# The second norm of a graph network's nodes: a diagonal matrix on TensorE in place of ScalarE's pass, and VectorE's steps in another order

## Chip, cores and metric

The kernel runs on one core of a Trainium2 chip. The metric is device time in microseconds, the median of the runs shown. The profiled execution is a single run of its own, with its own time.

## What is computed

The reference takes 50,000 nodes with 128 features, normalizes them, runs an attention layer over 50,000 edges, a batch norm, a two-layer perceptron and a second batch norm, adds the input, and then runs a convolution over the same edges. What matters here is the step from the perceptron's output `z` to the convolution's input:

```python
h = _batchnorm(h, bn2_g, bn2_b)          # over all nodes: (z - mean) / sqrt(var + eps) * gamma + beta, per feature
x = x + h                                 # x2, one row for each node
h = jnp.maximum(_layernorm(x, axis=-1), 0.0)          # over the 128 features of each node
g = h * (out_deg ** (-0.5))[:, None]      # what the edges of the convolution gather
```

Once mean and variance over all nodes are known, the batch norm is one scale and one shift for each of the 128 features.

## The kernel before

The work goes in stages with a barrier of all engines between them: prepare, edges, residual (`b_` in the names of the trace), perceptron (`c_`), second norm (`d_`, `normed_stage`), convolution (`e_`) and output (`f_`). The change is in `normed_stage`, L1440 to L1626, and in the four lines of `output_stage` that read two of its results.

`normed_stage` works on 98 groups: 97 of 512 nodes (4 tiles of 128 rows) and a last one of 336. The values `z` come with features on the partitions, as 128x512 blocks. The first 42 groups (`KEPT`) lie in SBUF in the tile `resident`, and x2 is written back there; from group 42 on a block is loaded from HBM into `d_zT`, and x2 goes to `d_x` and is stored to HBM. For both kinds, the input rows are loaded into `d_xg`, and the result is stored from `d_g`. All rings have 6 slots.

For one group the steps are:

1. ScalarE, `normed` (L1525): the batch norm of the block, scale and shift for each partition, into `d_zn` (L1534).
2. TensorE, `turn` (L1613): four transposes into one of two PSUM banks (L1621). It waits for `d_zn` and for VectorE's reading of that bank two groups ago.
3. VectorE, `residual` (L1569): the bank plus `d_xg` gives x2 (L1581); it waits for that, four BATCH_NORM_STATS2 (L1588), it waits for those, four aggregations into `d_mv` (L1593).
4. ScalarE, `norm_scale` (L1537): logarithm of the four variances (L1540), a wait for it, and an exponential (L1543): `d_rstd`, one over the deviation.
5. VectorE, `constants` (L1596): four small operations on 128x4 values. L1600 gives the shift, L1603 the scale times the degree's factor, L1605 a copy of the scale for the output stage, L1607, after a wait for L1600, the shift times the degree's factor (`d_gshift`).
6. ScalarE, `scaled_rows` (L1546): four activations with Relu, one for each tile, with these constants (L1555), into `d_g`.

Each engine gets its program from `walk`, which takes a list of pairs (lag, step) and writes, for unit u, each step of the list in turn, for the group u less its lag. The order of that list is the order of the instructions on an engine, and nothing on an engine overtakes:

```python
for lag, fn in stages:
    at = u - lag
    if 0 <= at <= units:
        fn(Step(eng, at, at // ring, at % ring, at % 2, at == units, sizes, ring, at < keep))
...
walk(act, NG, RING, [(0, normed), (3, scaled_rows), (2, norm_scale)], NODE_SIZES, KEPT)
walk(dve, NG, RING, [(2, constants), (0, residual)], NODE_SIZES, KEPT)
walk(pe, NG, RING, [(0, turn)], NODE_SIZES)
```

With `keep`, most units are in two hardware loops of six units a turn, one for kept groups and one for the others, and the units at the beginning, between the loops and at the end are written out. `unrolled=True` writes all of them out.

SyncE issues the stage's transfers. In unit u it issues the loads of group u (`load`, L1490 and L1493; after group u-6 has left the slots) and then the stores of group u-5 (L1499 and L1502; the one of `d_g` waits for ScalarE's `scaled_rows` of that group). GpSimd scatters the order of the edges meanwhile (L1632), 391 instructions in all, the last 141 of them in this stage. ScalarE and VectorE also turn the two tables of degrees into factors at the beginning of the stage (L1519, L1522, L1566).

Of the kernel before, what the change touches and what calls it, by code (L numbers as in the profile page):

```python
# [28 lines left out]
ALU = mybir.AluOpType  # L29
# [3 lines left out]
P = 128  # L33
N = 50000
D = 128
# [8 lines left out]
NG = 97  # L44
# [143 lines left out]

def group_rows(t, s):

    return t[s.index, :, 0:s.width] if s.tail else t[bass.ds(s.index, 1), :, :].rearrange("a p n -> p (a n)")
# [51 lines left out]
def build(nc, x, src, dst, edge_attr, Wq, Wk, We, Wv, bn1_g, bn1_b, W1, b1, W2, b2, bn2_g, bn2_b,  # L243
          W_self, W_inter, out):
    ctx = ExitStack()
    with ctx:
# [31 lines left out]
        k["scale2"] = sb("scale2", [P, NC])  # L278
        k["shift2"] = sb("shift2", [P, NC])
# [1160 lines left out]
def normed_stage(nc, k, x):  # L1440

    ctx = Stage(nc)
    with ctx:
# [3 lines left out]
        def sem(name):  # L1447
# [6 lines left out]
        zn = sb("zn", [P, R, 512])  # L1454
# [5 lines left out]
        rstd = sb("rstd", [P, R, 4])  # L1460
        gscale = sb("gscale", [P, R, 4])
        gshift = sb("gshift", [P, R, 4])
# [6 lines left out]
        zn_ready, turned, x2_ready, stats_ready, mv_ready = (  # L1469
            sem("zn_ready"), sem("turned"), sem("x2_ready"), sem("stats_ready"), sem("mv_ready"))  # L1470
# [9 lines left out]
        with nc.Block() as block:  # L1480
            @block.sync
            def _(sp):
                def load(s):
                    w = s.width
                    free = s.ago(R)
                    if not s.kept:
                        if s.had(R):
                            sp.wait_ge(zn_ready, free)
                        of = group_rows(k["zT"], s)
                        sp.dma_start(zT[:, s.slot, 0:w], of).then_inc(z_landed[s.slot], 16)  # L1490
                    if s.had(R):
# [22 lines left out]
            def _(act):  # L1514
# [8 lines left out]
                act.wait_ge(sems[4], 1)  # L1523

                def normed(s):  # L1525
                    w = s.width
                    if not s.kept:
                        act.wait_ge(z_landed[s.slot], s.moved())
                    if s.had(R):
                        act.wait_ge(turned, s.ago(R))  # L1530
                    if s.kept:
                        act.sem_inc(act_held, 1)
                    of = resident_cols(k, s) if s.kept else zT[:, s.slot, 0:w]
                    act.activation(zn[:, s.slot, 0:w], of, ACT.Identity,  # L1534
                                   bias=tiles[4][:, :], scale=tiles[3][:, :]).then_inc(zn_ready, 1)

                def norm_scale(s):  # L1537
                    r, n = s.rows, s.tiles
                    act.wait_ge(mv_ready, s.done)
                    act.activation(lnvar[0:r, s.slot, 0:n], mv[0:r, s.slot, 0:n, 1], ACT.Ln,  # L1540
                                   bias=k["eps"][0:r, :]).then_inc(ln_ready, 1)
                    act.wait_ge(ln_ready, s.done)
                    act.activation(rstd[0:r, s.slot, 0:n], lnvar[0:r, s.slot, 0:n], ACT.Exp, scale=-0.5)\  # L1543
                        .then_inc(rstd_ready, 1)

                def scaled_rows(s):  # L1546
# [7 lines left out]
                    for j in range(n):  # L1554
                        last = act.activation(g[0:r, s.slot, j, :], of[:, j, :], ACT.Relu,  # L1555
                                              bias=gshift[0:r, s.slot, j:j + 1],
                                              scale=gscale[0:r, s.slot, j:j + 1])
                    last.then_inc(g_ready, 1)

                walk(act, NG, RING, [(0, normed), (3, scaled_rows), (2, norm_scale)], NODE_SIZES, KEPT)  # L1560

            @block.vector
            def _(dve):
                norm_constants(k, None, dve, k["bn2"], k["g2"], k["be2"], tiles, sems)[1]()
                for t, rs, cs in deg_parts:
                    dve.tensor_scalar(t[rs, cs], t[rs, cs], 1.0, None, ALU.max).then_inc(deg_clipped, 1)  # L1566
                dve.wait_ge(deg_ready, 4)

                def residual(s):  # L1569
# [8 lines left out]
                    if s.kept:  # L1578
# [4 lines left out]
                                      xg[0:r, s.slot, 0:n, :], ALU.add).then_inc(x2_ready, 1)  # L1583
                    dve.wait_ge(x2_ready, s.done)
                    if s.kept:
                        dve.sem_inc(held, 1)
                    for j in range(n):
                        last = dve.bn_stats(stat[0:r, s.slot, j, :], to[:, j, :])  # L1588
                    last.then_inc(stats_ready, 1)
                    dve.wait_ge(stats_ready, s.done)  # L1590
# [5 lines left out]
                def constants(s):  # L1596

                    r, n = s.rows, s.tiles
                    dve.wait_ge(rstd_ready, s.done)
                    dve.scalar_tensor_tensor(cols(k["shift2"], s, 4), mv[0:r, s.slot, 0:n, 0], -1.0,  # L1600
                                             rstd[0:r, s.slot, 0:n], ALU.mult, ALU.mult)\
                        .then_inc(shift_ready, 1)
                    dve.tensor_tensor(gscale[0:r, s.slot, 0:n], rstd[0:r, s.slot, 0:n], cols(out_deg, s, 4),  # L1603
                                      ALU.mult)
                    dve.tensor_copy(cols(k["scale2"], s, 4), rstd[0:r, s.slot, 0:n])  # L1605
                    dve.wait_ge(shift_ready, s.done)
                    dve.tensor_tensor(gshift[0:r, s.slot, 0:n], cols(k["shift2"], s, 4), cols(out_deg, s, 4),  # L1607
                                      ALU.mult).then_inc(gshift_ready, 1)

                walk(dve, NG, RING, [(2, constants), (0, residual)], NODE_SIZES, KEPT)  # L1610

            @block.tensor
            def _(pe):  # L1613
                def turn(s):
                    r = s.rows
                    pe.wait_ge(zn_ready, s.done)
                    if s.had(2):

                        pe.wait_ge(x2_ready, s.ago(2))
                    for j in range(s.tiles):  # L1620
                        last = pe.transpose(banks[s.bank][0:r, j * D:(j + 1) * D],  # L1621
                                            zn[:, s.slot, j * r:(j + 1) * r], k["ident"][:, :])
                    last.then_inc(turned, 1)

                walk(pe, NG, RING, [(0, turn)], NODE_SIZES)
# [141 lines left out]
def output_stage(nc, k, out):  # L1767
# [4 lines left out]
    with ctx:  # L1772
# [26 lines left out]
        with nc.Block() as block:  # L1799
# [37 lines left out]
            def _(act):  # L1837
                def norm(s):
# [9 lines left out]
                    for j in range(n):  # L1848
                        t = s.index * 4 + j
                        sc, sh = (v[0:r, t:t + 1] if s.tail else v[0:r, bass.ds(t, 1)]  # L1850
                                  for v in (k["scale2"], k["shift2"]))
# [105 lines left out]
```

## Time and profile before

| what | value |
|---|---|
| median of 3 runs | 3592.93 us (3592.79 to 3594.76) |
| profiled execution, its own time | 3589.25 us |
| its span | 3587.5 us |
| mean granted TensorE clock, share of full | 0.858 |
| busy: TensorE, VectorE, ScalarE, GpSimd | 70%, 68%, 52%, 66% of the span |

The shares are over stages with different limits, so they say little on one stage. The page's 40 slices of the span are 90 us each; the second norm, 2464 to 2755 us, lies in slices 28 to 31, where ScalarE reads 5, 9, 9 and 6 tenths and TensorE 6, 3, 3 and 4.

### The profile page before, as it was taken

Reading aid. Unit: us, or ns where it says so; the run is one execution under the profiler, and the core shown is the slowest. Engines: PE = TensorE matmul, PEld = TensorE weight load, DVE = VectorE, ACT = ScalarE, POOL = GpSimd, SP = SyncE. Lnnn points to the kernel's source line nnn. Section 1 sums busy time; section 2 is a strip of 40 time slices with the busy share of each in tenths; the row PEclk is TensorE's granted clock in tenths of the full one; section 3 lists DMA queues with packets and bytes.
Section 4 is the critical chain, followed back from the end, with each engine's and each line's share of the span. In section 5 each row is a group of like instructions: output and inputs, shape, how many; then the busy total and the mean of one; then the engine's idle time right before and its main releaser. Section 6 shows DMA issues by size and latency. Waiting matters only on the chain. (4 is left out here: it accounts for less than half of the span.)

```text
span 3587.5 us, 66537 instructions
## 1 busy us (share of the span) xinstructions
PE 2506.2 (70%) x14109; PEld 1930.6 (54%) x14109; DVE 2456.0 (68%) x9937; ACT 1881.1 (52%) x5510; POOL 2382.3 (66%) x2165
## 2 busy tenths in 40 slices
PE   4566666666666666666666989996334777887898
PEld 3455544545554554454456964443222665777888
DVE  9666666666666666666665656666886445567998
ACT  0455555555555555555552334445996012446887
POOL 0577777777777777777774557775731777774343
PEclk9888888888888888888887999997555799999999
DMA  8244444444444444444446950344697223344576
GB/s 334 71 90 90 90 87 86 89 89 90 90 91 88 89 90 89 90 90 87 88 86 204 367 207 1 109 154 147 200 372 261 65 83 104 124 139 144 174 251 222
DMA packets 316343, 486.40 MB, mean 136 GB/s; under 512 B 61963, under 2 KB 138923, under 8 KB 312727
## 3 DMA queue, kind: packets, MB, share of 16 engines
q1 hardware_dynamic: 193364, 350.90, 28.9%
q0 software_dynamic: 106336, 106.13, 16.5%
q10 hardware_dynamic: 16354, 26.27, 2.0%
q8 instruction: 92, 1.51, 0.2%
q14 instruction: 197, 1.61, 0.1%
HBM read 278.83 MB, written 204.24 MB: 135 GB/s over the span
## 5 line engine op out<-in xcount | busy, mean ns | idle before, releaser
L694 POOL DMA_INDIRECT rows_in<-in_x_dram,ends x782 | 768.6, 983 | 345.8 <-issue 237.2
L700 POOL DMA_INDIRECT table<-group,target x391 | 631.5, 1615 | 156.0 <-issue 119.2
L1761 PE MATMUL bank<-e_g,e_hot 128*128 x2344 | 395.0, 318 | 124.1 <-DVE e_hot L1722 109.6
L1632 POOL DMA_INDIRECT order<-pair,order_at x391 | 375.7, 961 | 154.7 <-issue 130.6
L1702 POOL DMA_INDIRECT e_g<-g,e_order x391 | 374.6, 958 | 122.0 <-issue 106.4
L1761 PEld LDWEIGHTS bank<-e_g,e_hot 128*128 128x128 f32 x2344 | 334.2, 209 | 185.0 <-issue 165.5
L1722 DVE TENSOR_SCALAR e_hot<-e_wide,e_key,block_base 128x256 f32<-128x256 f32 x586 | 258.7, 443 | 244.1 <-SPq L1685 96.2
L956 ACT ACTIVATE h<-rows_in,negmean 128x128 f32<-128x128 f32 (+1 forms) x782 | 249.8, 390 | 288.7 <-DVE negmean L747 285.2
L1080 PE MATMUL bank<-message,same 128*128 128x144 f32 (+1 forms) x782 | 190.6, 380 | 239.4 <-issue 119.7
L1063 PE MATMUL bank<-Wkv,hT 128*128 128x256 f32 (+1 forms) x782 | 293.3, 461 | 77.3 <-ACT hT L983 77.3
L1099 PE MATMUL bank<-base_high,ident_h 128*128 128x196 f16 x391 | 114.7, 293 | 318.1 <-DVE chosen L839 311.6
L763 DVE TENSOR_TENSOR same<-bank,dst_f 128x256 f32<-128x256 f32 x196 | 83.0, 424 | 353.0 <-PE bank L1043 327.2
L1080 PEld LDWEIGHTS bank<-message,same 128*128 128x128 f32 (+1 forms) x782 | 141.9, 245 | 283.9 <-issue 143.4
L736 DVE BATCH_NORM_STATS2 stat<-rows_in 128x6 f32<-128x128 f32 (+1 forms) x782 | 170.1, 280 | 160.8 <-DMA rows_in<-in_x_dram,ends 159.9
L1099 PEld LDWEIGHTS bank<-base_high,ident_h 128*128 128x128 f16 x391 | 43.2, 110 | 409.6 <-DVE chosen L839 380.3
L1831 POOL TENSOR_TENSOR f_total<-f_hs,f_h 128x512 f32<-128x512 f32 x98 | 124.9, 1274 | 200.9 <-DVE f_hs L1875 200.9
L1739 ACT ACTIVATE e_acc<-bank 128x256 f32<-128x256 f32 x196 | 75.2, 384 | 348.5 <-PE bank L1761 345.1
L1621 PE MATMUL bank<-ident,d_zn 128*128 128x128 f32 x392 | 108.8, 434 | 175.5 <-ACT d_zn L1534 175.2
L1063 PEld LDWEIGHTS bank<-Wkv,hT 128*128 128x128 f32 (+1 forms) x782 | 137.6, 221 | 136.2 <-ACT hT L983 136.2
L1421 PE MATMUL bank<-c_y,W 128*128 128x512 f32 x392 | 186.4, 599 | 8.4 <-ACT c_y L1368 8.4
L1621 PEld LDWEIGHTS bank<-ident,d_zn 128*128 128x128 f32 x392 | 70.1, 216 | 214.3 <-ACT d_zn L1534 148.9
L948 ACT ACTIVATE q<-bank 128x256 f32<-128x256 f32 x196 | 75.2, 384 | 209.1 <-PE bank L1067 209.1
(229 smaller groups left out, 7535.9 us busy)
## 6 DMA issues: line engine op xcount, KB each, us to landing
table<-a_zeros SPq DMA_DIRECT2D x26, 1084.5 KB
b_acc<-table SPq DMA_DIRECT2D x97, 288.0 KB
attr<-in_edge_attr_dram SPq DMA_DIRECT2D x195, 128.0 KB, 2.1
xn<-in_x_dram SPq DMA_DIRECT2D x97, 256.0 KB
h_nodes<-hn SPq DMA_DIRECT2D x97, 256.0 KB
b_h<-h_nodes SPq DMA_DIRECT2D x97, 256.0 KB
d_xg<-in_x_dram SPq DMA_DIRECT2D x97, 256.0 KB
g<-d_g SPq DMA_DIRECT2D x97, 256.0 KB, 3.9
```

Source lines behind the costliest of these rows:

```text
L694: pool.indirect_dma_start(rows_in[0:s.rows, s.slot, j, end, :], None, x, bass.IndirectOffsetOnAxis(ends[0:s.rows, 2 * s.index + j, end:end ...
L700: pool.indirect_dma_start(table, bass.IndirectOffsetOnAxis(target[0:s.rows, 2 * s.index + j:2 * s.index + j + 1], 0), group[0:s.rows, s.sl ...
L736: last = dve.bn_stats(stat[0:s.rows, s.slot, a, :], rows_in[0:s.rows, s.slot, a // 2, a % 2, :])
L956: last = act.activation(h[0:r, s.slot, a, :], rows_in[0:r, s.slot, a // 2, a % 2, :], ACT.Relu, bias=negmean[0:r, s.slot, a:a + 1])
L1063: pe.matmul(kv[s.slot][0:r, j, :, :].rearrange("p a f -> p (a f)"), hT[:, s.slot, 2 * j, 0:r], k["Wkv"][:, :], start=True, stop=True)
L1080: last = pe.matmul(grp[0:r, j, :], same[0:r, s.slot, j, 0:r], message[0:r, s.slot, j, :], start=True, stop=True)
L1421: last = pe.matmul(up[s.bank][c][:, 0:w], k["W1"][:, c * D:(c + 1) * D], y[:, s.slot, 0:w], start=True, stop=True)
L1621: last = pe.transpose(banks[s.bank][0:r, j * D:(j + 1) * D], zn[:, s.slot, j * r:(j + 1) * r], k["ident"][:, :])
L1632: pool.indirect_dma_start(k["order"], bass.IndirectOffsetOnAxis(k["order_at"][0:r, t:t + 1], 0), k["pair"][0:r, t, :], None).then_inc(stor ...
L1702: pool.indirect_dma_start(g[0:r, t % GR, :], None, k["g"], bass.IndirectOffsetOnAxis(order[0:r, t, 0:1], 0)).then_inc(landed[t % GR], 16)
L1722: dve.tensor_scalar(hot[:, i % HR, :], wide[:, :], key[:, bass.ds(tile, 1)], k["block_base"][:, i:i + 1], ALU.subtract, ALU.is_equal)\
L1761: last = pe.matmul(spans[:, bass.ds(bank + 4 * c, 4), :].rearrange("p a n -> p (a n)"), hot[:, i % HR, c * P:(c + 1) * P], rows, start=Fal ...
```

## The change

The batch norm's scale becomes a diagonal matrix, the identity times the scale (`scale_diag`, made once by VectorE). TensorE now takes the raw block of `z` as the stationary operand and multiplies it with that matrix, which turns and scales in one; a second matmul into the same place of the bank, the shift broadcast over the rows times the identity, adds the shift. ScalarE's `normed` and the tile `d_zn` go away. VectorE's four small operations become two: `shift` writes beside the scale in a joint tile `norm2`, into which ScalarE's exponential has written the scale, and `weighted` multiplies both with the degree's factor in one operation. VectorE's list has five steps with lags 0, 1, 3, 0 and 3. TensorE's walk is written out in full. The output stage reads its scale and shift from `norm2`.

```diff
+def norm_cols(t, s, first, last):
+
+    if s.tail:
+        return t[0:s.rows, s.index, first:last, :]
+    return t[:, bass.ds(s.index, 1), first:last, :].rearrange("p a c j -> p (a c) j")
...
-        k["scale2"] = sb("scale2", [P, NC])
-        k["shift2"] = sb("shift2", [P, NC])
+        k["norm2"] = sb("norm2", [P, NG + 1, 2, 4])
...
-        zn = sb("zn", [P, R, 512])
+        scale_diag = sb("scale_diag", [P, P])
...
-                            sp.wait_ge(zn_ready, free)
+                            sp.wait_ge(turned, free)
...
-                act.wait_ge(sems[4], 1)
-
-                def normed(s):
...
-                    act.activation(zn[:, s.slot, 0:w], of, ACT.Identity,
-                                   bias=tiles[4][:, :], scale=tiles[3][:, :]).then_inc(zn_ready, 1)
-
...
-                    act.activation(rstd[0:r, s.slot, 0:n], lnvar[0:r, s.slot, 0:n], ACT.Exp, scale=-0.5)\
-                        .then_inc(rstd_ready, 1)
+                    act.activation(norm_cols(k["norm2"], s, 0, 1), lnvar[0:r, s.slot, 0:n].unsqueeze(1), ACT.Exp,
+                                   scale=-0.5).then_inc(rstd_ready, 1)
...
-                walk(act, NG, RING, [(0, normed), (3, scaled_rows), (2, norm_scale)], NODE_SIZES, KEPT)
+                walk(act, NG, RING, [(3, scaled_rows), (2, norm_scale)], NODE_SIZES, KEPT)
...
+                dve.wait_ge(sems[4], 1)
+                dve.tensor_scalar(scale_diag[:, :], k["ident"][:, :], tiles[3][:, :], None, ALU.mult)\
+                    .then_inc(diag_ready, 1)
...
+                def stats(s):
...
                     for j in range(n):
-                        last = dve.bn_stats(stat[0:r, s.slot, j, :], to[:, j, :])
+                        last = dve.bn_stats(stat[0:r, s.slot, j, :], of[:, j, :])
                     last.then_inc(stats_ready, 1)
+
+                def mean_var(s):
...
-                def constants(s):
-
+                def shift(s):
                     r, n = s.rows, s.tiles
                     dve.wait_ge(rstd_ready, s.done)
-                    dve.scalar_tensor_tensor(cols(k["shift2"], s, 4), mv[0:r, s.slot, 0:n, 0], -1.0,
-                                             rstd[0:r, s.slot, 0:n], ALU.mult, ALU.mult)\
+                    dve.scalar_tensor_tensor(norm_cols(k["norm2"], s, 1, 2), mv[0:r, s.slot, 0:n, 0].unsqueeze(1),
+                                             -1.0, norm_cols(k["norm2"], s, 0, 1), ALU.mult, ALU.mult)\
                         .then_inc(shift_ready, 1)
-                    dve.tensor_tensor(gscale[0:r, s.slot, 0:n], rstd[0:r, s.slot, 0:n], cols(out_deg, s, 4),
-                                      ALU.mult)
-                    dve.tensor_copy(cols(k["scale2"], s, 4), rstd[0:r, s.slot, 0:n])
+
+                def weighted(s):
+                    r, n = s.rows, s.tiles
                     dve.wait_ge(shift_ready, s.done)
-                    dve.tensor_tensor(gshift[0:r, s.slot, 0:n], cols(k["shift2"], s, 4), cols(out_deg, s, 4),
-                                      ALU.mult).then_inc(gshift_ready, 1)
-
-                walk(dve, NG, RING, [(2, constants), (0, residual)], NODE_SIZES, KEPT)
+                    if s.had(R):
+                        dve.wait_ge(g_ready, s.ago(R))
+                    dve.tensor_tensor(gnorm[0:r, s.slot, :, :], norm_cols(k["norm2"], s, 0, 2),
+                                      cols(out_deg, s, 4).unsqueeze(1).broadcast_to([r, 2, 4]), ALU.mult)\
+                        .then_inc(gshift_ready, 1)
+
+                walk(dve, NG, RING, [(0, residual), (1, mean_var), (3, shift), (0, stats), (3, weighted)],
+                     NODE_SIZES, KEPT)
...
-                    pe.wait_ge(zn_ready, s.done)
+                    if not s.kept:
+                        pe.wait_ge(z_landed[s.slot], s.moved())
...
-                        last = pe.transpose(banks[s.bank][0:r, j * D:(j + 1) * D],
-                                            zn[:, s.slot, j * r:(j + 1) * r], k["ident"][:, :])
+                        to = banks[s.bank][0:r, j * D:(j + 1) * D]
+                        pe.matmul(to, of[:, j * r:(j + 1) * r], scale_diag[:, :], start=True, stop=False)
+                        last = pe.matmul(to, tiles[4][:, 0:1].broadcast_to([P, r]), k["ident"][:, :], start=False,
+                                         stop=True)
                     last.then_inc(turned, 1)
 
-                walk(pe, NG, RING, [(0, turn)], NODE_SIZES)
+                walk(pe, NG, RING, [(0, turn)], NODE_SIZES, KEPT, unrolled=True)
```

## Rows read from the trace of the kernel before

**Rows 1.** Busy time by stretch: us, each engine's busy us (instructions), clock, DMA share, GB/s.

```profile
2540.00:2560.00 20.00, 7.75 (x28) 5.01 (x28) 16.30 (x90) 19.12 (x49) 15.13 (x17) 0.50 0.54 176
2660.00:2680.00 20.00, 8.12 (x30) 5.35 (x31) 16.86 (x92) 19.48 (x52) 0.00 (x0) 0.50 1.03 378
```

**Rows 2.** Waits from 2500 to 2580 us: total, times, longest.

```profile
PE bank L1621 <- ACT d_zn L1534: 50.5, 28, 2.1
...
ACT d_g L1555 <- DVE d_gshift L1607: 0.2, 1, 0.2
```

**Rows 3.** Timeline of ScalarE, kept groups, inside a loop: start, us.

```profile
2541.13 1.65 ACT L1555 ACTIVATE d_g<-resident,d_gshift,d_gscale 128x128 f32 x4
2542.68 0.28 ACT L1540 ACTIVATE d_lnvar<-d_mv,eps 128x4 f32<-128x4 f32 x1
2543.00 0.20 ACT L1543 ACTIVATE d_rstd<-d_lnvar 128x4 f32<-128x4 f32 x1
2543.18 0.81 ACT L1534 ACTIVATE d_zn<-resident,d_bn_shift,d_bn_scale 128x512 f32 x1
2543.94 1.65 ACT L1555 ACTIVATE d_g<-resident,d_gshift,d_gscale 128x128 f32 x4
```

**Rows 4.** Timeline of VectorE in the same turn.

```profile
2542.05 0.88 DVE L1588 BATCH_NORM_STATS2 d_stat<-resident 128x6 f32 x4
2543.07 0.38 DVE L1593 BATCH_NORM_AGGREGATE d_mv<-d_stat 128x2 f32<-128x6 f32 x4
2543.36 0.14 DVE L1600 SCALAR_TENSOR_TENSOR shift<-d_mv,d_rstd 128x4 f32 x1
...
2543.64 0.16 DVE L1607 TENSOR_TENSOR d_gshift<-shift,out_deg 128x4 f32 x1
```

**Rows 5.** Instructions on the tile d_stat: count, duration min/median/max in ns, first and last start.

```profile
L1588 DVE BATCH_NORM_STATS2 d_stat<-resident x168: 274/278/296, 2474.0 to 2591.2; 128x6 f32 x120, 128x6 f32<-128x128 f32 x48
```

**Rows 6.** Timeline in the second loop; in brackets idle time ahead and its releaser.

```profile
2641.30 0.20 ACT L1543 ACTIVATE d_rstd<-d_lnvar 128x4 f32<-128x4 f32 x1
2641.64 0.16 DVE L1600 SCALAR_TENSOR_TENSOR shift<-d_mv,d_rstd 128x4 f32 x1 [0.17 <-ACT d_rstd L1543]
2641.75 0.16 DVE L1603 TENSOR_TENSOR d_gscale<-d_rstd,out_deg 128x4 f32<-128x4 f32 x1
...
2642.29 0.69 DVE L1581 TENSOR_TENSOR d_x<-bank,d_xg 128x512 f32<-128x512 f32 x1 [0.20 <-issue]
```

**Rows 7.** Timeline at the stage's end, where the units are written out.

```profile
2747.72 0.20 ACT L1543 ACTIVATE d_rstd<-d_lnvar 128x4 f32<-128x4 f32 x1
...
2747.95 0.16 DVE L1600 SCALAR_TENSOR_TENSOR shift<-d_mv,d_rstd 128x4 f32<-128x4 f32 x1
...
2748.18 0.16 DVE L1607 TENSOR_TENSOR d_gshift<-shift,out_deg 128x4 f32<-128x4 f32 x1
2748.37 1.65 ACT L1555 ACTIVATE d_g<-d_x,d_gshift,d_gscale 128x128 f32<-128x128 f32 x4 [0.45 <-DVE d_gshift L1607]
...
2750.88 1.65 ACT L1555 ACTIVATE d_g<-d_x,d_gshift,d_gscale 84x128 f32<-84x128 f32 x4 [0.44 <-DVE d_gshift L1607]
```

**Rows 8.** Instructions that write the tile d_g: duration in ns, first and last start.

```profile
L1555 ACT ACTIVATE d_g<-d_x,d_gshift,d_gscale x224: 477/479/497, 2598.0 to 2752.1; 128x128 f32<-128x128 f32 x110, 84x128 f32<-84x128 f32 x2
L1555 ACT ACTIVATE d_g<-resident,d_gshift,d_gscale x168: 477/479/496, 2477.9 to 2596.4; 128x128 f32 x120, 128x128 f32<-128x128 f32 x48
```

**Rows 9.** Timeline of TensorE for one group, between the rows 3 and 4.

```profile
2541.32 1.11 PE L1621 MATMUL bank<-ident,d_zn 128*128 128x128 f32 x4 [1.77 <-ACT d_zn L1534]
```

**Rows 10.** Busy time by stretch, as rows 1: residual stage, then convolution.

```profile
1960.00:2110.00 150.00, 146.54 (x1215) 138.98 (x1215) 89.55 (x301) 45.61 (x77) 79.47 (x76) 1.00 0.99 365
2900.00:3000.00 100.00, 72.20 (x434) 59.68 (x433) 49.27 (x109) 22.38 (x58) 75.92 (x80) 0.95 0.29 91
```

**Rows 11.** Transfers on the tile d_zT, issue to landing.

```profile
DMA to landing us min/median/max: 3.8/4.9/5.5
```

**Rows 12.** Timeline of VectorE at the stage's beginning.

```profile
2467.80 0.16 DVE L1151 TENSOR_TENSOR d_bn_shift<-be,d_bn_log 128x1 f32<-128x1 f32 x1
```

More of the change, by code:

```diff
@@ L1459, in normed_stage @@
         lnvar = sb("lnvar", [P, R, 4])
-        rstd = sb("rstd", [P, R, 4])
-        gscale = sb("gscale", [P, R, 4])
-        gshift = sb("gshift", [P, R, 4])
+        gnorm = sb("gnorm", [P, R, 2, 4])
         x_landed = [sem(f"x_landed{i}") for i in range(R)]
@@ L1468, in normed_stage @@
         order_stored = sem("order_stored")
-        zn_ready, turned, x2_ready, stats_ready, mv_ready = (
-            sem("zn_ready"), sem("turned"), sem("x2_ready"), sem("stats_ready"), sem("mv_ready"))
+        diag_ready, turned, x2_ready, stats_ready, mv_ready = (
+            sem("diag_ready"), sem("turned"), sem("x2_ready"), sem("stats_ready"), sem("mv_ready"))
         act_held = sem("act_held")
@@ L1522, in _ @@
                     act.activation(t[rs, cs], t[rs, cs], ACT.Exp, scale=-0.5).then_inc(deg_ready, 1)
-                act.wait_ge(sems[4], 1)
-                def normed(s):
[L1526 to L1533, printed above, removed]
-                    act.activation(zn[:, s.slot, 0:w], of, ACT.Identity,
-                                   bias=tiles[4][:, :], scale=tiles[3][:, :]).then_inc(zn_ready, 1)
                 def norm_scale(s):
@@ L1555, in scaled_rows @@
                         last = act.activation(g[0:r, s.slot, j, :], of[:, j, :], ACT.Relu,
-                                              bias=gshift[0:r, s.slot, j:j + 1],
-                                              scale=gscale[0:r, s.slot, j:j + 1])
+                                              bias=gnorm[0:r, s.slot, 1, j:j + 1],
+                                              scale=gnorm[0:r, s.slot, 0, j:j + 1])
                     last.then_inc(g_ready, 1)
-                walk(act, NG, RING, [(0, normed), (3, scaled_rows), (2, norm_scale)], NODE_SIZES, KEPT)
+                walk(act, NG, RING, [(3, scaled_rows), (2, norm_scale)], NODE_SIZES, KEPT)
             @block.vector
@@ L1586, in residual @@
                         dve.sem_inc(held, 1)
+                    of = resident_rows(k, s) if s.kept else x2[0:r, s.slot, 0:n, :]
                     for j in range(n):
-                        last = dve.bn_stats(stat[0:r, s.slot, j, :], to[:, j, :])
+                        last = dve.bn_stats(stat[0:r, s.slot, j, :], of[:, j, :])
                     last.then_inc(stats_ready, 1)
+                def mean_var(s):
+                    r, n = s.rows, s.tiles
                     dve.wait_ge(stats_ready, s.done)
@@ L1602, in constants @@
                         .then_inc(shift_ready, 1)
-                    dve.tensor_tensor(gscale[0:r, s.slot, 0:n], rstd[0:r, s.slot, 0:n], cols(out_deg, s, 4),
-                                      ALU.mult)
-                    dve.tensor_copy(cols(k["scale2"], s, 4), rstd[0:r, s.slot, 0:n])
+                def weighted(s):
+                    r, n = s.rows, s.tiles
                     dve.wait_ge(shift_ready, s.done)
-                    dve.tensor_tensor(gshift[0:r, s.slot, 0:n], cols(k["shift2"], s, 4), cols(out_deg, s, 4),
-                                      ALU.mult).then_inc(gshift_ready, 1)
@@ L1612, in _ @@
             @block.tensor
             def _(pe):
+                pe.wait_ge(diag_ready, 1)
                 def turn(s):
                     r = s.rows
-                    pe.wait_ge(zn_ready, s.done)
+                    if not s.kept:
+                        pe.wait_ge(z_landed[s.slot], s.moved())
                     if s.had(2):
                         pe.wait_ge(x2_ready, s.ago(2))
+                    of = resident_cols(k, s) if s.kept else zT[:, s.slot, 0:s.width]
                     for j in range(s.tiles):
-                        last = pe.transpose(banks[s.bank][0:r, j * D:(j + 1) * D],
-                                            zn[:, s.slot, j * r:(j + 1) * r], k["ident"][:, :])
+                        to = banks[s.bank][0:r, j * D:(j + 1) * D]
+                        pe.matmul(to, of[:, j * r:(j + 1) * r], scale_diag[:, :], start=True, stop=False)
+                        last = pe.matmul(to, tiles[4][:, 0:1].broadcast_to([P, r]), k["ident"][:, :], start=False,
+                                         stop=True)
@@ L1848, in norm @@
                     for j in range(n):
-                        t = s.index * 4 + j
-                        sc, sh = (v[0:r, t:t + 1] if s.tail else v[0:r, bass.ds(t, 1)]
-                                  for v in (k["scale2"], k["shift2"]))
+                        sc, sh = (norm_cols(k["norm2"], s, c, c + 1)[:, :, j:j + 1].rearrange("p c j -> p (c j)")
+                                  for c in range(2))
                         last = act.activation(h[0:r, s.slot, j, :], of[:, j, :], ACT.Relu,
```

## The prediction

> **What bounds the stage now.** I read the busy time by stretch first. In the kept half of the second norm ScalarE is busy 19.12 of 20 us and VectorE 16.30, TensorE only 7.75; in the other half ScalarE 19.48 and VectorE 16.86, with the DMA engines at a share of 1.03 [rows 1]. The waits say the same: in 80 us ScalarE waited 0.2 us for VectorE's constants, while TensorE waited 50.5 us for ScalarE's normed block [rows 2]. The length of the stage comes from the starts of `d_g`: from the first, 2477.9, to the last, 2752.1, are 97 steps from group to group and three activations inside the last group, 0.39 us each; so 273.0 us for 97 steps, **2.81 us each** [rows 8].
>
> Then the timeline of one step, because two things of equal length lie in it. ScalarE's own work is four activations 1.55 us, logarithm 0.32, exponential and change-over 0.18, normed block 0.76: 2.81 us without a gap [rows 3]. Beside it runs a **circle between two engines**. ScalarE's list puts the activations of group k ahead of `norm_scale` of group k+1. So the exponential of k+1 comes after the activations of k; VectorE's constants of k+1 wait for that exponential; the activations of k+1 wait for those constants. At the stage's end, where ScalarE has no normed block left, the circle stands alone: activations start at 2748.37 and at 2750.88, 2.51 us apart, with 0.44 us of waiting for `d_gshift` [rows 7]. Now the circle hides behind ScalarE's 2.81 us, barely.
>
> **The change, part by part.**
>
> *ScalarE* loses the normed block, 0.76 us a group [rows 3]; 2.05 us stay. That much is free only if nothing else takes its place.
>
> *The circle* keeps all of its ScalarE part, since the list still says `scaled_rows` (lag 3), then `norm_scale` (lag 2). What changes is VectorE's part. In its new list `shift` and `weighted` of one group are parted by `stats` of a group three later. The activations of k wait for `weighted` of k, the last step of unit k+3. Then ScalarE needs its activations and the exponential of k+1; `shift` of k+1 waits for that in unit k+4, four BATCH_NORM_STATS2 follow, and only then `weighted` of k+1. Nothing breaks this: the lag of 3 is for the group, but the exponential for group k+1 is queued behind the activations of k. Queued behind the waiting `shift` are the statistics of a group whose x2 has long been there; TensorE, two banks ahead, does not need them.
>
> The step inside the loops, term by term:
> - activations to logarithm 1.55, logarithm 0.32, exponential 0.20: 2.07 us [rows 3].
> - end of the exponential to start of `shift`: 2641.50 to 2641.64, 0.14 [rows 6].
> - `shift` to the next start on VectorE: 0.11 [rows 6].
> - four statistics: 0.88 us busy less the last one's length of 0.28 gives three starts, 0.20 each, so four take 0.79 [rows 4, 5].
> - `weighted`, a small operation of 0.16 [rows 4], and 0.14 from its end to ScalarE, taken as for `shift`: 0.30.
> - changing from one step function to the next in a loop: ahead of the residual 0.20 us were spent on issue [rows 6]. Behind a long operation this is hidden; behind the short `shift` it may not be. Bounds 0 and 0.20; I take 0.10, as `shift` covers part of it.
>
> Sum **3.51 us, against 2.81**. Where units are written out, the bare circle of 2.51 us already holds all that stays; I take out the 0.23 from L1600 to L1607 and put in 0.08 and the statistics' 0.79: 3.15 us [rows 7]. The last three steps have no statistics: 2.36 us. Of the 97 steps 72 are in loops, 22 written out, 3 at the end: 252.7 + 69.3 + 7.1 = 329.1 us, **56.1 us more** than 273.0.
>
> A rule of the Trainium skill bears on the statistics' term (VectorE: DVE Perf Modes, "The DRAIN you can't avoid"): a next VectorE operation starts only when the pipeline is empty. Here the rows disagree: operations of 278 ns start 197 ns apart. By the rule the four would take 1.11 us and the step 3.83; the sum would be some 30 us higher. I go by the row.
>
> *VectorE's two operations in place of four* take 0.2 us of its work a group and the interleaving takes away the waits for its own results, 0.14 us each (2542.93 to 2543.07) [rows 4]. Both are worth nothing: VectorE now waits over 1 us a group for the exponential. Its work stands at about 2 us: residual 0.7, statistics 0.8, aggregation 0.3, two small ones 0.2.
>
> *TensorE* gets eight matmuls for four transposes. The transposes start (1.11 - 0.42) / 3 = 0.23 us apart at clock 0.50, which is 1.2 GHz [rows 1, 9]. In the residual stage a group also has eight matmuls of this form, two into each place; 1215 records for 76 groups (its 76 GpSimd instructions) are 16 a group, two for each matmul, 0.12 us each at 2.4 GHz [rows 10]. So a group costs TensorE 1.93 us at 2.4 GHz and 16 x 0.23 = 3.7 at 1.2. Which level holds? The new stage would have 16 records in 3.5 us, 457 in 100 us; the nearest row is the convolution's stretch with 434, granted 0.95 [rows 10]. I take 2.4 GHz nearly always, and the cost as nothing: 1.9 us lie beside a step of 3.5, with a bank to spare. If it were the lower clock the step would be 3.7 plus a hand-over, up to 3.9.
>
> The Trainium skill (TensorE: Matmul & The Clock Gate, "Part 4: PE-mode transpose") says that transposes do not raise the clock; the stage's 0.50 agrees [rows 1], and by that rule real matmuls would now raise it, which would make the lower clock unlikely.
>
> *Transfers.* The load of a `d_zT` goes out behind the store of `d_g` of six groups ago. `weighted` now closes unit k+3 where `constants` stood at the head of unit k+2, so the loads go out nearer to their use. From the end of the activations to those three steps later: issues 0.8, landing L, TensorE 1.93, residual 0.7, aggregation 0.3, `shift` 0.1, statistics 0.8, `weighted` 0.3, activations 1.6, together 6.5 + L within three steps, 10.5 us. L is 4.9 us now with the DMA engines full [rows 1, 11]; the demand falls by a fifth with the longer step, and L should come down to about 3.8, its shortest now. So it just fits. With L at 4.9 the step is 3.8 in that half: 55 x 0.3 = 16 us more, kept for the range. TensorE's code written out in full means more instruction loading; the edge and convolution stages run that way, and I give it nothing.
>
> *Beginning.* The first block can be turned at 2468, after the shift constant [rows 12], not after ScalarE's normed block; but the first activations now need four groups turned and VectorE's fourth unit closed. With the first turn 3.7 us and three at 1.9, that is 2477.4, plus 0.7 + 0.3 + 0.1 + 0.8 + 0.3: 2479.6 against 2477.9, 2 us later. The diagonal matrix is one 128x128 operation ahead of this. The output stage's other slices change no count of instructions.
>
> **Total:** +56 + 2 = +58 us on 3589.25, so 3647. The median of the runs lies 3.7 us above the profiled execution's; against it the same sum gives 3651.
>
> **Rivals.**
> 1. *Faster: the circle does not close.* Had ScalarE the exponential of k+1 done before VectorE comes to `shift`, the step would fall to the engines' own work: ScalarE 2.05 and hand-over, VectorE 2.0 to 2.2, say 2.2 us for the 42 kept groups. In the other half a group moves four blocks of 512 x 128 x 4 bytes, 1.05 MB; at 378 GB/s [rows 1] that is 2.77 us, so nearly nothing is to be had there. Then 42 x 0.6 = 25 us less: 3568. The point is the order of ScalarE's list: this needs `norm_scale` of k+1 ahead of the activations of k, and the trace of before shows exponential after activations in each step [rows 3]. 5%. By the Trainium skill's rule above, VectorE's own work would be about 2.7 us a group, and even this gain would be gone.
> 2. *The lower TensorE clock holds*, step 3.7 to 3.9: 97 x 1.0 = 97 us more, 3690. For it: 0.50 through all of this stage now. Against: the residual and convolution rows. 8%.
> 3. *The circle closes but slack elsewhere shortens it*, so that the step stays near 2.8: no change. Nothing in the terms allows it. 3%.
>
> **Numbers.** The forecast, a step of 3.3 to 3.7 us, 84%. Lower end: no change-over cost, hand-overs as in the written-out part, 3.3 in the loops: 72 x 0.2 = 15 less, and a few from the rest: 3628. Upper end: 0.20 change-over, late loads in the second half, 7 + 16 us, and part of rival 2: 3685. That leaves out rival 1, 3 and most of rival 2. About 0.2%, 7 us, is what can be told from no change: faster 5%, same 3%, slower 92%.
>
> **What would show it.** After the change ScalarE's largest wait in this stage should be `d_g` for VectorE's `weighted` operation, 1.2 to 1.5 us a group; VectorE's should be `shift` for the exponential, over 1 us; statistics must stand between `shift` and `weighted`; starts of `d_g` 3.4 to 3.6 us apart in loops and 3.15 where written out; ScalarE busy about 6 tenths. TensorE's clock above 0.9 and 16 records a group. Wrong if the starts of `d_g` lie under 3 us apart, if TensorE is busy throughout at 0.50, or if its main wait is for `d_zT`.

## The result, and the profile after

| | before | after |
|---|---|---|
| median of 5 runs | 3592.79 us (3588.81 to 3594.76) | 3670.31 us (3668.24 to 3672.61) |
| profiled execution, its span | 3587.5 us | 3670.9 us |

The change makes the kernel slower, by a ratio of **1.0218, 95% interval 1.0204 to 1.0232**. The difference of the medians is 77.5 us, that of the two profiled spans 83.4 us.

The starts of `d_g` say where it lies (instructions on a tile: duration in ns, first and last start; before: [rows 8]):

```profile
L1545 ACT ACTIVATE d_g<-d_x,d_gnorm x224: 477/479/497, 2634.1 to 2836.3; 128x128 f32<-128x128 f32 x110, 84x128 f32<-84x128 f32 x2
L1545 ACT ACTIVATE d_g<-resident,d_gnorm x168: 477/479/495, 2481.2 to 2630.5; 128x128 f32 x120, 128x128 f32<-128x128 f32 x48
```

Taken over the same 97 steps, 2836.3 - 2481.2 - 1.2 = 353.9 us in place of 273.0: 3.65 us a step, not 2.81. In the kept half a step is (2630.5 - 2481.2 - 1.2) / 41 = 3.61 us (before, by the same sum, 2.86), in the other half, with 55 steps, 3.65 (before 2.78). So the 81 us are in this stage alone.

One step in a loop of the kept half, ScalarE's timeline first:

```profile
2549.20 1.65 ACT L1545 ACTIVATE d_g<-resident,d_gnorm 128x128 f32 x4 [1.49 <-DVE d_gnorm L1608]
2550.75 0.28 ACT L1530 ACTIVATE d_lnvar<-d_mv,eps 128x4 f32<-128x4 f32 x1
2551.16 0.20 ACT L1533 ACTIVATE norm<-d_lnvar 128x4 f32 x1
2552.85 1.26 ACT L1545 ACTIVATE d_g<-resident,d_gnorm 128x128 f32 x3 [1.49 <-DVE d_gnorm L1608]
```

And VectorE's:

```profile
2549.59 0.37 DVE L1593 BATCH_NORM_AGGREGATE d_mv<-d_stat 128x2 f32<-128x6 f32 x4
2551.55 0.16 DVE L1599 SCALAR_TENSOR_TENSOR norm<-d_mv,norm 128x4 f32 x1 [1.60 <-ACT norm L1533]
2551.70 0.87 DVE L1585 BATCH_NORM_STATS2 d_stat<-resident 128x6 f32 x4
2552.49 0.15 DVE L1608 TENSOR_TENSOR d_gnorm<-norm,out_deg 128x8 f32 x1
```

Read as a circle: activations, logarithm, exponential (ends 2551.36), `shift` 2551.55, four statistics, `weighted` 2552.49, activations 2552.85. The two engines take turns: ScalarE stands still for 1.49 us, VectorE for 1.60, and none of the engines' work fills the step. Where ScalarE had the normed block before, it now waits. The waits from 2500 to 2600 us add up to the same thing (total, times, longest; before, ScalarE's was 0.2 us in 80 [rows 2]):

```profile
DVE norm L1599 <- ACT norm L1533: 42.1, 28, 1.7
ACT d_g L1545 <- DVE d_gnorm L1608: 41.1, 27, 1.6
```

In the other half most steps in the loop take between 3.39 us, the regular one, and 3.9, and every few groups one takes 4.3 to 5.8. The waits from 2660 to 2760 us name what is late there:

```profile
ACT d_g L1545 <- DVE d_gnorm L1608: 41.7, 26, 3.6
PE bank L1629 <- DMA d_zT<-zT: 37.6, 24, 3.3
DVE d_x L1574 <- PE bank L1630: 33.6, 19, 3.9
```

One such step, in the timeline:

```profile
2696.74 0.35 SPq L1506 DMA_DIRECT2D g<-d_g  x1
2697.29 0.35 SPq L1494 DMA_DIRECT2D d_zT<-zT  x1
...
2702.17 0.65 PE L1629 MATMUL bank<-d_scale_diag,d_zT 128*128 128x128 f32 x2 [2.61 <-DMA d_zT<-zT]
...
2705.85 0.69 DVE L1574 TENSOR_TENSOR d_x<-bank,d_xg 128x512 f32<-128x512 f32 x1 [3.93 <-PE bank L1630]
```

The load goes out behind the store of `d_g`; 4.9 us later, as TensorE's wait ends, the block is there. The group's matmuls then take 3.7 us, twice their time at the full clock, and they are nearly all of the 3.93 us that VectorE waits. By stretch (before: [rows 1]; columns as there) TensorE has the full clock in parts of both halves only:

```profile
2520.00:2540.00 20.00, 14.63 (x92) 13.67 (x93) 11.23 (x60) 11.68 (x35) 15.12 (x17) 0.83 0.45 139
2540.00:2560.00 20.00, 10.91 (x86) 9.77 (x85) 11.46 (x62) 10.42 (x31) 15.12 (x17) 1.00 0.46 145
2740.00:2760.00 20.00, 15.23 (x83) 14.55 (x82) 8.39 (x48) 10.20 (x30) 0.00 (x0) 0.67 0.80 268
```

In the kept half the lower clock costs nothing: between 2520 and 2540 us, at 0.83, the steps take 3.65 to 3.81 us as elsewhere.

### The profile page after: what moved, and what is told of

It reads as the page before. It is cut to its first block and busy times, and to the rows that moved or that the text cites. A ratio compares the mean times of both kernels' runs of the same rounds, so it can differ in the third digit from the quotient of the medians.

```text
span 3670.9 us, 68474 instructions
## 1 busy us (share of the span) xinstructions
PE 2616.8 (71%) x15285; PEld 2059.1 (56%) x15285; DVE 2419.9 (66%) x9742; ACT 1812.3 (49%) x5412; POOL 2379.9 (65%) x2165
## 5 line engine op out<-in xcount | busy, mean ns | idle before, releaser
L1439 PE MATMUL bank<-c_hidden,W 128*128 128x512 f32 x392 | 183.5, 591 | 0.0
L1071 PEld LDWEIGHTS bank<-Wq,hT 128*128 128x128 f32 (+1 forms) x782 | 166.6, 213 | 29.7 <-issue 0.3
L1889 DVE TENSOR_TENSOR f_times<-f_hs,f_h 128x512 f32<-128x512 f32 x98 | 172.7, 1762 | 13.4 <-DVE f_hs L1883 6.2
```

Source lines behind the costliest of these rows:

```text
L1439: last = pe.matmul(down[s.bank][:, 0:w], k["W2"][:, c, :], hidden[:, s.slot, c, 0:w], start=c == 0, stop=c == 1)
L1889: dve.tensor_tensor(times[0:r, s.slot, 0:n, :], hs[0:r, s.slot, 0:n, :], h[0:r, s.slot, 0:n, :], ALU.mult).then_inc(times_ready, 1)
```

## The experiments

Steps below are worked out as above, from the starts of `d_g`: kept half over 41 steps, other half over 55. All ratios are against the kernel before on the same chip. It took 3585.8 and 3585.9 us in the first and the third set of four runs and 3592.8 in the second; the expectations stand on the scale of 3592.8, so where the two differ I read the ratio and give the time that it makes of 3592.8.

| run | time, us | ratio (95%) | kept | other |
|---|---|---|---|---|
| after | 3670.3 | 1.0218 (1.0204 to 1.0232) | 3.61 | 3.65 |
| act_first | 3616.8 | 1.0089 (1.0072 to 1.0106) | 2.65 | 3.38 |
| stats_ahead | 3646.3 | 1.0163 (1.0147 to 1.018) | 3.09 | 3.66 |
| matmul_only | 3598.6 | 1.0035 (1.0025 to 1.0045) | 3.02 | 2.90 |
| order_only | 3918.2 | 1.0925 (1.0906 to 1.0943) | 6.53 | 6.00 |
| store6 | 3656.3 | 1.0183 (1.0159 to 1.0206) | 3.58 | 3.33 |
| dose | 3696.7 | 1.028 (1.0259 to 1.0301) | 3.85 | 3.76 |
| written_out | 3663.1 | 1.0192 (1.0175 to 1.0209) | 3.34 | 3.58 |
| first_written_6 | 3573.0 | 0.9946 (0.9929 to 0.9962) | 2.21 | 2.86 |
| order_lag4 | 3655.1 | 1.0191 (1.0173 to 1.0208) | 3.61 | 3.47 |
| matmul_written_6 | 3564.7 | 0.9946 (0.9925 to 0.9967) | 2.63 | 2.66 |
| first_written_7 | 3553.1 | 0.9913 (0.9894 to 0.9932) | 2.05 | 2.76 |
| act_first_store6 | 3567.1 | 0.9949 (0.9928 to 0.9969) | 2.24 | 2.89 |

**Opening the circle on ScalarE's side.**

```diff
-                walk(act, NG, RING, [(3, scaled_rows), (2, norm_scale)], NODE_SIZES, KEPT)
+                walk(act, NG, RING, [(2, norm_scale), (3, scaled_rows)], NODE_SIZES, KEPT)
```

> Edit: in the changed kernel ScalarE's list gets norm_scale ahead of scaled_rows; nothing else. Theory (circle: the exponential of group k+1 is queued behind the activations of group k, and VectorE's shift waits for it): the circle opens, kept groups fall from 3.66 us a step in the loop to the engines' own work, 2.2 to 2.5 us. In the second half the loads of zT still go out only after the activations of six groups ago (6.5 + L over three steps), so 3.3 to 3.6 us a step there. Time about 3670 - 41 x 1.25 - 55 x 0.2 = 3608 (3590 to 3625). Rival (TensorE's eight matmuls, or VectorE's own work, set the step): the order of ScalarE's two steps changes nothing, 3665 to 3675.

Two steps of one list change places, and of the 2.18% that the change cost 0.89% is left, 3625 us on the expectation's scale, the end of its range. The kept half is 2.65 us a step, a little above the range: steps of 2.17 alternate with ones above 3, where VectorE waits for the input rows (from 2510 to 2570 us):

```profile
DVE resident L1574 <- DMA d_xg<-in_x_dram: 15.0, 17, 1.8
```

The rival falls: the same work on TensorE and VectorE fits into 2.65 us. The other half comes to 3.38, inside the range that was given for late loads.

**Taking the statistics out of the circle.** In `[(0, residual), (1, mean_var), (3, shift), (0, stats), (3, weighted)]` the pair `(0, stats)` goes ahead of `(3, shift)`.

> Edit: in the changed kernel VectorE's list has stats ahead of shift instead of behind it: residual, mean_var, stats, shift, weighted. Same instructions, same lags. Theory: the circle stays closed but loses the four statistics, 0.79 us: loop steps of kept groups 3.66 - 0.79 = 2.87 us, written-out ones 3.28 to about 2.5 (or VectorE's own work of about 2.2 if that is longer). Second half 3.3 to 3.5, bound by the loads. Time about 3670 - 41 x 0.79 - 55 x 0.15 = 3630 (3615 to 3645). Rival (VectorE's throughput or TensorE bound): no change, 3665 to 3675.

Written-out steps fell from 3.28 to 2.59 us, steps in the kept loop from 3.66 to 3.13: the direction and most of the size, 0.53 to 0.69 in place of 0.79. The other half, expected at 3.3 to 3.5, did not gain at all (3.66): its regular steps are shorter, but 17 steps from there on are above 4 us where the changed kernel has 12, so what the circle gives is lost again. The ratio makes 3651 us, 6 above the range.

**Putting more into it.** `(1, mean_var)` goes between `(3, shift)` and `(0, stats)`.

> Edit: in the changed kernel VectorE's shift is put ahead of mean_var: residual, shift, mean_var, stats, weighted. Same instructions; four aggregations, about 0.30 us in starts, now also lie between shift and weighted. Theory (what lies between shift and weighted adds to the circle one for one): kept steps 3.66 + 0.30 = 3.96 in the loop and 3.28 + 0.30 = 3.58 written out; time about 3670 + 41 x 0.3 + 55 x 0.25 = 3696 (3688 to 3702). Rival (VectorE's total work or TensorE bound): no change, 3667 to 3673.

Steps in the kept loop 3.92, written out 3.56: 0.26 and 0.28 us more for the four aggregations of 0.30; the time is in the range. Together with stats_ahead, what lies between `shift` and `weighted` counts almost one for one where units are written out (0.28 of 0.30, 0.69 of 0.79), and somewhat less in the loop (0.26 and 0.53). That VectorE's work did not change makes its throughput a dead rival.

**The matmul part alone.**

```diff
-                walk(dve, NG, RING, [(0, residual), (1, mean_var), (3, shift), (0, stats), (3, weighted)],
+                walk(dve, NG, RING, [(2, shift), (2, weighted), (0, residual), (0, stats), (0, mean_var)],
```

> Edit: the changed kernel with VectorE's steps back in the order and lags of before (shift and weighted at lag 2, then residual, statistics, aggregation of one group); the diagonal matmul and the two small operations stay. Theory: the matmul part alone is a gain; the circle without statistics is 2.5 us written out and about 2.8 in loops, VectorE's own work with its waits about 2.5; loads again go out early, so the second half is near 2.8. Time 3593 - 5 to - 25, so 3570 to 3590. Rival (the matmuls cost the time: TensorE at its lower clock or its port to PSUM): steps stay at 3.3 to 3.7 and the time at 3650 to 3675.

This missed: slower than before by 0.35%, 3605 us on the expectation's scale, and not faster. Written-out steps are the expected 2.5 to 2.6, but those in the kept loop 3.13. VectorE's timeline shows why; between its two operations, and behind the second, there is time in which nothing runs:

```profile
2544.36 0.16 DVE L1599 SCALAR_TENSOR_TENSOR norm<-d_mv,norm 128x4 f32 x1
2544.66 0.17 DVE L1608 TENSOR_TENSOR d_gnorm<-norm,out_deg 128x8 f32 x1
```

ScalarE starts 0.22 us after the end of the second one. So 0.14 and 0.22 us pass between the operations; in matmul_written_6, below, where both walks are written out, it is 0.03 and 0.14. In these gaps the trace of the loop has register instructions, 57 ns on VectorE and 46 ns on ScalarE, that the trace of the written-out walks does not have. In loops the small operations are cheap and the changes from step to step are not.

**The order alone.** The kernel before, with its four small operations split between `shift` (one) and `weighted` (three), and VectorE's list as in the change.

> Edit: the kernel before, with only VectorE's work cut into the five steps of the change, in its order and with its lags (the four small operations stay four, ScalarE's normed block and the transposes stay). Theory: the order alone makes the circle of 3.3 to 3.7 us a step; ScalarE's block of 0.76 lies in the time in which it waits. Kept groups 3.5 to 3.8; second half 3.4 to 3.8, since the loads go out as late as in the change. Time 3650 to 3680. Rival (the matmuls are the cause): 3580 to 3600, or faster by what the interleaving saves on VectorE.

It took 9.25% more, 332 us, far outside the range, by a second circle that the expectation overlooked. Timeline of the three engines:

```profile
2544.54 1.65 ACT L1555 ACTIVATE d_g<-resident,d_gshift,d_gscale 128x128 f32 x4 [3.73 <-DVE d_gshift L1618]
2546.09 0.28 ACT L1540 ACTIVATE d_lnvar<-d_mv,eps 128x4 f32<-128x4 f32 x1
2546.41 0.20 ACT L1543 ACTIVATE d_rstd<-d_lnvar 128x4 f32<-128x4 f32 x1
2547.10 0.81 ACT L1534 ACTIVATE d_zn<-resident,d_bn_shift,d_bn_scale 128x512 f32 x1 [0.49 <-issue]
2547.97 1.12 PE L1633 MATMUL bank<-ident,d_zn 128*128 128x128 f32 x4 [5.92 <-ACT d_zn L1534]
2549.34 0.69 DVE L1581 TENSOR_TENSOR resident<-bank,d_xg 128x512 f32 x1 [4.95 <-PE bank L1633]
```

The normed block that VectorE's next unit needs stands in ScalarE's list behind activations that wait for the end of VectorE's unit. Everything runs one after the other. So in this order the removal of the normed block is not a cost but a necessity, and the run says nothing on the change's own circle. The next one does.

```diff
-                walk(act, NG, RING, [(0, normed), (3, scaled_rows), (2, norm_scale)], NODE_SIZES, KEPT)
+                walk(act, NG, RING, [(0, normed), (4, scaled_rows), (3, norm_scale)], NODE_SIZES, KEPT)
```

> Edit: order_only with ScalarE's activations and norm_scale one unit later (lags 4 and 3 in place of 3 and 2), so that the normed block of the next group no longer stands behind the exponential that VectorE waits for. Transposes, normed block and four small operations stay. Theory: the circle of the change alone is left, as long as in the change plus 0.1 to 0.2 for the third and fourth small operation: 3.3 to 3.5 written out, 3.7 to 3.9 in the kept loop, second half 3.5 to 3.8. Time 3660 to 3695, although TensorE has no matmul of the change. Rival (the loss of the change is the matmuls', and order_only was slow for its own reason only): 3580 to 3600.

3.61 us a step in the kept half (3.65 in its loop, a little under the expected 3.7), the changed kernel's own figure, with transposes and no matmul of the change, and with TensorE busy 12.25 of 40 us (from 2500 us):

```profile
2500.00:2540.00 40.00, 12.25 (x44) 7.87 (x44) 24.17 (x141) 30.75 (x77) 30.54 (x32) 0.50 0.46 145
```

This settles the main cause: VectorE's order, not the matmuls. The ratio makes 3661 us, in the range.

**Earlier loads.** `walk(sp, NG, RING, [(0, load), (5, store)], ...)` gets `(6, store)`.

> Edit: in the changed kernel SyncE stores group u-6 in unit u instead of u-5, so the loads of a group go out one step earlier, behind the activations of seven groups ago. Theory (late loads of zT make the steps of 4.4 to 5.8 us in the second half; the circle sets the rest): kept groups stay at 3.66 in the loop, the second half comes down from a mean of 3.66 to the circle's 3.39, 55 x 0.26 = 14 us less: 3652 to 3662. Rival (the long steps come from TensorE's clock, or from DMA engines being full): no change, 3667 to 3673.

The kept half hardly moves, the other is 3.33 a step with no step above 3.6: 14 us by the medians, 0.32 x 55 = 18 by the steps. The clock of that half did not rise with it, 0.88 in the changed kernel and 0.89 in store6 (first line changed kernel, the others store6):

```profile
2640.00:2836.00 196.00, 117.24 (x798) 108.24 (x796) 98.47 (x563) 109.07 (x321) 5.06 (x6) 0.88 0.83 275
2640.00:2818.00 178.00, 111.53 (x786) 102.34 (x785) 97.36 (x562) 108.90 (x320) 7.53 (x8) 0.89 0.91 301
2748.34 0.80 PE L1629 MATMUL bank<-d_scale_diag,d_zT 128*128 128x128 f32 x2 [0.78 <-DMA d_zT<-zT]
2752.16 0.69 DVE L1574 TENSOR_TENSOR d_x<-bank,d_xg 128x512 f32<-128x512 f32 x1 [0.57 <-PE bank L1630]
```

The group of the last two lines has its matmuls at the lower clock: they take 3.8 us, VectorE waits 0.57 us for them, and the step is 3.48 us. Call a group slow when more than 1.9 us lie between the starts of its first and its last matmul record; at the full clock it is 1.8. Of the 56 groups from `d_zT`, 17 are slow in store6 and 18 in the changed kernel. In the changed kernel each of the twelve steps above 4.2 us has a slow group, and no step without one is above 3.9. Step by step, 18.4 of the 20.7 us between the two runs lie in the 18 steps with a slow group, and 2.3 in the other 38. So it takes both: a slow group costs next to nothing when its block is there in time, and a late block little when the clock is full. In these two runs the rival is half right.

**No loops.** ScalarE's and VectorE's walks with `unrolled=True`.

> Edit: the changed kernel with ScalarE's and VectorE's walks of this stage written out in full, as TensorE's is. Theory (register work at the head of each step in a loop lies in the circle's hand-overs, 0.38 us a step for kept groups and 0.11 for the others): all steps near 3.28 for kept groups and 3.15 for the others, but late loads stay. 30 x 0.38 + 42 x 0.15 = 18 us less: 3645 to 3658. Rival (the loops cost nothing, kept steps differ by what they read): 3667 to 3673; or slower if loading the longer programs costs time.

The kept half comes down from 3.61 to 3.34 us a step; the other from 3.65 to 3.58, its regular steps 3.15, but the long ones stay. 7 us in all where 18 were expected; the ratio makes 3662, 4 above the range. What the other half's regular steps save is mostly lost again in the long ones.

**The mends together, and which of them pays.**

> Edit: the three mends together: norm_scale ahead of scaled_rows on ScalarE, walks of ScalarE and VectorE written out, SyncE's stores one unit later. Theory: circle open, hand-overs short, loads early: kept groups 2.0 us a step (the written-out steps of act_first took 1.96 to 2.09), second half at what the DMA engines carry, 2.75 us a step. 41 x 2.0 + 55 x 2.75 = 233 us against 273 before: 3592 - 40 = 3552 (3540 to 3570), faster than both kernels. Rival (loads stay late, or TensorE's eight matmuls drop to the lower clock between bursts): second half 3.2 or more, 3575 or more.

> Edit: the changed kernel with norm_scale ahead of scaled_rows and SyncE's stores one unit later, loops kept. Theory: circle open and loads early; kept loop groups bound by VectorE's and ScalarE's own work with loop overhead, 2.3 to 2.5 us a step (2.6 in act_first, with late loads of the input rows); second half 2.8 to 2.9. Time 3575 to 3590. Rival (the writing out did it, the order and the loads little): 3600 or more.

Both beat the kernel before, by 0.54 and 0.51%. The first misses its range by 3 us, its kept half 2.21 instead of 2.0: the regular steps are 1.98, but every eighth takes 3.1 to 3.7, with VectorE waiting 1.6 to 1.9 us for the input rows, and one of 4.9 waits for a `d_zT`. The second comes to 3574 by its ratio, 1 us better than its range. Once the circle is open, a regular step in the loop takes 2.17 us against 1.98 written out, 0.19 more, where it was 0.38 with the circle closed (3.66 and 3.28). In the means, 2.24 against 2.21, almost nothing of it is left, because the written-out kernel loses it again in waits for its input rows. So a loop costs most where it lies in the circle.

> Edit: matmul_only with ScalarE's and VectorE's walks written out and SyncE's stores one unit later. Theory (in matmul_only the kept loop took 3.13 us a step and written-out units 2.59, the difference being register work in the circle): kept groups 2.6 all through, 30 x 0.57 = 17 us less; second half 2.75, what the DMA engines carry, 55 x 0.15 = 8 us less. Time 3598 - 25 = 3573 (3562 to 3582). Rival (loops cost nothing): 3595.

By the ratio 3573 us, as expected; 2.63 and 2.66 us a step. The last one stores in unit u+7:

> Edit: first_written_6 with SyncE's stores in unit u+7. Theory (the long steps of 4 to 5.8 us left in its second half come from loads that go out too late): loads go out a step earlier still, second half from 2.87 to 2.75 us, 55 x 0.12 = 7 us less: 3566 (3558 to 3573). Rival (the DMA engines carry no more, share 1.0): no change, 3569 to 3577.

```profile
L1545 ACT ACTIVATE d_g<-d_x,d_gnorm x224: 477/479/495, 2560.7 to 2713.7; 128x128 f32<-128x128 f32 x110, 84x128 f32<-84x128 f32 x2
L1545 ACT ACTIVATE d_g<-resident,d_gnorm x168: 477/479/495, 2474.5 to 2559.9; 128x128 f32<-128x128 f32 x168
```

It is the fastest of all, 0.87% below the kernel before (interval 0.68 to 1.06%), which makes 3562 us, in the range. The earlier loads helped the kept half too, 2.05 us a step. By stretch:

```profile
2500.00:2540.00 40.00, 39.71 (x321) 37.22 (x320) 38.90 (x221) 39.17 (x121) 30.55 (x32) 1.00 0.86 266
2600.00:2680.00 80.00, 57.59 (x450) 52.11 (x448) 52.87 (x313) 57.47 (x170) 27.52 (x29) 1.00 1.03 371
```

In the kept half VectorE and ScalarE are now both busy 39 of 40 us, which is what an interleaving is for; in the other half the DMA share is 1.03, although matmul_written_6 does that half faster still, in 2.66 us a step. So this kernel is 31 us faster than the one before, once ScalarE's list, the loops and the stores are fitted to the change. How much the kernel before would gain from written-out walks and later stores was not tried; its own steps are 2.67 us where written out and mostly 2.8 in the loop of the kept half, so a part of the 31 us may not be the change's.

## Why the prediction was right, and where it was off

The mechanism was the predicted one, and the sum was short: 58 us were forecast, 77.5 came (83.4 between the profiled executions).

- *The circle.* As predicted: statistics between `shift` and `weighted`, each engine waiting for the other 1.5 to 1.6 us. ScalarE is busy 10.42 of 20 us, 5 tenths and not 6. act_first, dose and order_lag4 show it from three sides.
- *Its size in the kept loop*: 3.65 in place of 3.51. Logarithm to exponential took 0.41 and not 0.32, now that the exponential writes into a slice of `norm2` (in loops without it, order_lag4 has 0.31; written out, matmul_written_6 has 0.32 with it); exponential to `shift` 0.19 (0.14 forecast), `shift` to statistics 0.15 (0.21), `weighted` and its hand-over 0.36 (0.30); the statistics 0.79 as forecast. Written out, 3.28 in the kept half and 3.15 in the other, the forecast's figure. The other half's loop had 3.39. Taken together these nearly cancel: in store6, whose late blocks cost nothing, the 97 steps take 2818.4 - 2484.1 - 1.2 = 333.1 us, against a forecast of 329.1.
- *The step that failed was the transfers' term.* "So it just fits", put in the sum as nothing, left no room. The landing itself came out about as forecast: for the 48 blocks that TensorE waited for, issue to use took 2.6 to 4.9 us with a median of 3.9, against 3.8. But the term counted TensorE with 1.93 us a group, and where the clock was low it was up to 3.7. "2.4 GHz nearly always, and the cost as nothing" failed with it: 18 of the 56 groups from `d_zT` were slow. Between this kernel and store6 lie 353.9 - 333.1 = 21 us of the stage, most of the error, and nearly all of them where both met. The 16 us that the range kept for late loads were of about the right size for another reason, a landing of 4.9 us throughout; that is luck.
- *A sign of being wrong* did come true in the other half: TensorE's main wait there is for `d_zT`. As store6 has nearly as much of that wait (19.5 us from 2640 to 2700, against 23.1) and loses nothing by it, the wait alone did not tell the cost.
- *TensorE.* 86 records in 20 us are 16 a group, as predicted. The forecast of a clock above 0.9 did not hold: it was 0.83 to 1.00 in the kept half and 0.67 for 20 us in the other. The rival of a lower clock throughout did not come. The Trainium skill (TensorE: Matmul & The Clock Gate, "Part 4: PE-mode transpose") says that transposes do not raise the clock. The runs agree: order_lag4, with transposes, has 0.50 through the whole stage.
- *VectorE's own work.* The prediction took from the Trainium skill (VectorE: DVE Perf Modes, "The DRAIN you can't avoid") that a next operation starts only when the pipeline is empty, and by that 2.7 us a group. The same section of the Trainium skill adds that a next operation that is not held starts earlier. The four statistics here, 0.79 us together, agree with this second sentence, and so do steps of 1.98 in first_written_7 with all of VectorE's work in them.
- *Beginning.* `d_scale_diag` starts at 2469.45, right behind the last of the norm's constants, and the first activations at 2481.2, 11.8 us later; before it was 2477.9 less 2467.96, 9.9. The forecast was 2 us later. That TensorE's program is written out was given nothing; the page of the profile shows 1.70 MB on one of the instruction queues and not 1.51, and what this costs was not tried by itself.

## What to carry to other kernels

When steps of several groups are interleaved on two engines that feed each other, follow one group's result around both instruction lists and back, and add up everything that the lists put in between; the length of that circle is the step, whatever the engines' busy shares are. Interleaving moves work into such circles as easily as out of them, and the mend can be to swap two steps on the other engine. Ask also which transfers the changed order issues later: a load behind a store is as late as what is stored. And where two terms, a late transfer and a slower engine, are each put at nothing because the other leaves room, add them up once together.

## What had not been expected of the hardware

- A loop is not free between short operations: the same circle took 2.59 us written out and 3.13 in a loop (matmul_only). With the circle open, regular steps took 1.98 and 2.17.
- The DMA engines carried more than the 378 GB/s of [rows 1] that the first rival took as their end: with matmul_written_6, from 2640 to 2680 us,

```profile
2640.00:2680.00 40.00, 30.72 (x240) 27.85 (x240) 32.00 (x166) 29.99 (x90) 1.42 (x2) 1.00 1.05 395
```

  395 GB/s. A share above 1.0 is no proof that nothing more goes through.
- Nearly the same granted clock, 0.88 and 0.89 over the other half, went with steps of up to 5.8 us in the changed kernel and of at most 3.6 in store6, where the blocks were there one step sooner.
